# Moving the feed-forward quantisation and the split of v from VectorE to GpSimd in a fused attention and feed-forward kernel

### What is the reference?

```python
xn = layernorm(x)
# attention, causal, with a linear bias per head
q, k, v = (xn @ W).reshape(B, T, H, D) for W in (Wq, Wk, Wv)
q, k = rmsnorm(q, q_w), rmsnorm(k, k_w)
scores = einsum('bthd,bshd->bhts', q, k) / sqrt(D) - slope[h] * max(t - s, 0)
y = rmsnorm(softmax(where(t >= s, scores, -inf)) @ v, subln_w)
attn = y.transpose(0, 2, 1, 3).reshape(B, T, H * D) @ Wproj
# feed-forward with a quantised input
x_fp8 = clip(xn / input_scale, -448, 448).astype(float8_e4m3fn)
ffn = einsum('bsi,oi->bso', x_fp8.astype(f32) * input_scale, weight * weight_scale)
out = x + attn + ffn
```

### Which lines change?

The quantisation of a feed-forward tile gets buffers of its own (x_u, x_m) instead of a half of y_sq. Three of its operations run on GpSimd at the end of the head before (sum of the two parts, scaling, clipping), two on VectorE in step 0 of the head (exponent bits, rounding step), and the last two on GpSimd (add and subtract the rounding step). All splits of v move from VectorE to GpSimd, between its normalisations. ScalarE no longer waits for the quantised tile before it writes y_sq. GpSimd's clipping and scaling are divided otherwise: one operation scales, one clips on both sides. In head 0 the second mask waits for the splits of v, whose source lies in the buffer it writes.

```diff
--- before.py
+++ after.py
@@ -125,6 +125,8 @@
         wb = sb("wb", [P, KT, C], bf16)
         w8T = sb("w8T", [P, KT, C], bf16)
         xqT = sb("xqT", [P, KT, P], bf16)
+        x_u = sb("x_u", [P, KT * P])
+        x_m = sb("x_m", [P, KT * P])
 
         score_big = pb("score_big", [P, 1024])
         score_small = pb("score_small", [P, 512])
@@ -152,7 +154,11 @@
         wb_ready = sem("wb_ready")
         w8T_ready = sem("w8T_ready")
         w8T_read = sem("w8T_read")
+        ffn_scaled = sem("ffn_scaled")
         x_stepped = sem("x_stepped")
+        x_clipped = sem("x_clipped")
+        x_masked = sem("x_masked")
+        x_step_ready = sem("x_step_ready")
         xq_ready = sem("xq_ready")
         ffn_ready = sem("ffn_ready")
         ffn_added = sem("ffn_added")
@@ -201,13 +207,13 @@
         def over_heads(eng, body):
 
 
-            body(0, 0, None)
-            body(1, 1, 0)
+            body(0, 0, None, 0)
+            body(1, 1, 0, 1)
             with eng.Fori(1, H // 2 - 1) as pair:
-                body(pair * 2, 0, pair)
-                body(pair * 2 + 1, 1, None)
-            body(H - 2, 0, NT - 1)
-            body(H - 1, 1, None)
+                body(pair * 2, 0, pair, None)
+                body(pair * 2 + 1, 1, None, pair + 1)
+            body(H - 2, 0, NT - 1, None)
+            body(H - 1, 1, None, None)
 
         def scale_qk(eng, h, k):
@@ -292,7 +298,7 @@
             load_w(1, 1)
             load_wp(0, 0)
 
-            def head(h, par, tile):
+            def head(h, par, tile, after):
 
                 if not (isinstance(h, int) and h + 2 >= H):
                     sp.wait_ge(w_split, h + 1)
@@ -320,6 +326,12 @@
                 steps[0] += 1
                 ins.then_inc(pool_step, 1)
                 pool.wait_ge(pool_step, steps[0])
+
+            def then_x(ins, t, step):
+
+                ins.then_inc(x_stepped, 1)
+                pool.wait_ge(x_stepped, t * 3 + step)
+                pool.nop(nofuse=True)
 
             pool.memset(minus_half[:, :], -0.5)
             link(pool.memset(ident[:, :], 0.0))
@@ -378,6 +390,35 @@
                 past(pool, qkT_ready, n - 1)
                 scale_qk(pool, h, k)
 
+            def split_v(h, par, k):
+                n = NPAIR * h + k
+                pool.wait_ge(qkv_read, 2 * n + 2)
+                past(pool, yT_ready, 2 * (h - 1))
+                pool.nop(nofuse=True)
+                v = stage_of(h, k)[:, :, 2 * D:3 * D]
+                pool.tensor_copy(v_hi[:, par, 2 * k:2 * k + 2, :], v).then_inc(v_hi_done, 1)
+                pool.wait_ge(v_hi_done, n + 1)
+                pool.nop(nofuse=True)
+                pool.tensor_tensor(v_lo[:, par, 2 * k:2 * k + 2, :], v, v_hi[:, par, 2 * k:2 * k + 2, :].bitcast(f32),
+                                   ALU.subtract).then_inc(v_split, 1)
+
+            def clip_x(t):
+
+                tokens = slice(t * P, (t + 1) * P) if isinstance(t, int) else bass.ds(t * P, P)
+                flat = x_u[:, :].rearrange("p (k t) -> p k t", t=P)
+                then_x(pool.tensor_tensor(flat, xT_hi[:, :, tokens].bitcast(f32), xT_lo[:, :, tokens].bitcast(f32), ALU.add), t, 1)
+                then_x(pool.tensor_scalar(x_u[:, :], x_u[:, :], ffn_s[:, 1:2], 1.0, ALU.mult, ALU.mult), t, 2)
+                pool.tensor_scalar(x_u[:, :], x_u[:, :], E4M3_MAX, -E4M3_MAX, ALU.min, ALU.max).then_inc(x_clipped, 1)
+
+            def round_x(t):
+
+                pool.wait_ge(x_step_ready, t + 1)
+                past(pool, ffn_ready, t)
+                pool.nop(nofuse=True)
+                then_x(pool.tensor_tensor(x_u[:, :], x_u[:, :], x_m[:, :], ALU.add), t, 3)
+                pool.tensor_tensor(xqT[:, :, :].rearrange("p k t -> p (k t)"), x_u[:, :], x_m[:, :],
+                                   ALU.subtract).then_inc(xq_ready, 1)
+
             def norm_y(h, g, now):
 
                 pool.wait_ge(misc_read, misc_done(now, f"ss{g}"))
@@ -385,25 +426,38 @@
 
             pool.wait_ge(w_split, 1)
             split_w(1, 1)
-            for k in range(NPAIR):
-                norm_qk(0, k)
+            norm_qk(0, 0)
+            norm_qk(0, 1)
+            split_v(0, 0, 0)
+            norm_qk(0, 2)
+            norm_qk(0, 3)
+            for k in (1, 2, 3):
+                split_v(0, 0, k)
             pool.wait_ge(small_loaded, 80)
-
-            def head(h, par, tile):
+            pool.wait_ge(xT_read, 2 * KT)
+
+            def head(h, par, tile, after):
                 first, last = isinstance(h, int) and h == 0, is_last(h)
                 if not first:
                     norm_y(h - 1, 0, h)
+                if tile is not None:
+                    round_x(tile)
                 if not (isinstance(h, int) and h + 2 >= H):
                     split_w(h + 2, par)
                 if not last:
-                    norm_qk(h + 1, 0)
-                    norm_qk(h + 1, 1)
-                    norm_qk(h + 1, 2)
+                    for k in range(NPAIR - 1):
+                        split_v(h + 1, 1 - par, k)
+                        norm_qk(h + 1, k)
+                    split_v(h + 1, 1 - par, NPAIR - 1)
                 if not first:
                     norm_y(h - 1, 1, h)
                 if not last:
-                    norm_qk(h + 1, 3)
+                    norm_qk(h + 1, NPAIR - 1)
                 split_wp(h, par)
+                if after is not None:
+                    if first:
+                        pool.wait_ge(ffn_scaled, 1)
+                    clip_x(after)
 
             over_heads(pool, head)
             norm_y(H - 1, 0, H)
@@ -769,8 +823,6 @@
                     if s == 5 and not last:
                         make_bias(h + 1, 1 - par)
                     if s == 2 and not first:
-                        if tile is not None:
-                            act.wait_ge(xq_ready, tile + 1)
                         y_out(h - 1, 1)
                     if s in (2, 3, 4) and not last:
                         copy_qkv(h + 1, 2 * s - 1)
@@ -810,16 +862,6 @@
                 dve.tensor_scalar(qk_ms[:, k % 2, :], qk_ms[:, k % 2, :], 1.0 / D, EPS,
                                   ALU.mult, ALU.add).then_inc(qk_meansq, 1)
 
-            def split_v(h, par, k):
-                n = NPAIR * h + k
-                dve.wait_ge(qkv_read, 2 * n + 2)
-                past(dve, yT_ready, 2 * (h - 1))
-                v = stage_of(h, k)[:, :, 2 * D:3 * D]
-                dve.tensor_copy(v_hi[:, par, 2 * k:2 * k + 2, :], v).then_inc(v_hi_done, 1)
-                dve.wait_ge(v_hi_done, n + 1)
-                dve.tensor_tensor(v_lo[:, par, 2 * k:2 * k + 2, :], v, v_hi[:, par, 2 * k:2 * k + 2, :].bitcast(f32),
-                                  ALU.subtract).then_inc(v_split, 1)
-
             def qk_lo(h, par, k):
                 ps = first_ps(k) if isinstance(h, int) and h == 0 else job_ps(0, f"qkT{k}")
                 dve.wait_ge(qkT_hi_done, NPAIR * h + k + 1)
@@ -837,6 +879,8 @@
                 dve.wait_ge(scores_ready, n + 1)
                 if s == 0:
                     dve.wait_ge(bias_ready, h + 1)
+                if s == 1 and isinstance(h, int) and h == 0:
+                    dve.wait_ge(v_split, NPAIR)
 
                 s2, h2 = (s - 2, h) if s >= 2 else (s - 2 + NT, h - 1)
                 past(dve, pT_ready, CPH * h2 + CHUNK0[s2 + 1])
@@ -922,28 +966,15 @@
                 dve.tensor_tensor(xT_lo[:, kt, at], xT_bank(n), xT_hi[:, kt, at].bitcast(f32),
                                   ALU.subtract).then_inc(xT_read, 1)
 
-            def quantize_x(t):
-
-
-                u, m = (y_sq[:, 1, i * 2 * P:(i + 1) * 2 * P] for i in range(2))
-                tokens = slice(t * P, (t + 1) * P) if isinstance(t, int) else bass.ds(t * P, P)
-                parts = (xT_hi[:, :, tokens], xT_lo[:, :, tokens])
-
-                def then(step, ins):
-
-                    ins.then_inc(x_stepped, 1)
-                    dve.wait_ge(x_stepped, t * 6 + step)
-
-                flat = "p (k t) -> p k t"
-                then(1, dve.tensor_tensor(u.rearrange(flat, t=P), parts[0].bitcast(f32), parts[1].bitcast(f32), ALU.add))
-                then(2, dve.tensor_scalar(u, u, ffn_s[:, 1:2], E4M3_MAX, ALU.mult, ALU.min))
-                then(3, dve.tensor_scalar(u, u, -E4M3_MAX, None, ALU.max))
-                then(4, dve.tensor_scalar(m.bitcast(i32), u.bitcast(i32), 0x7F800000, None, ALU.bitwise_and))
-                then(5, dve.tensor_scalar(m, m, 2.0 ** -6, 1.5 * 2.0 ** 20, ALU.max, ALU.mult))
-                then(6, dve.tensor_tensor(u, u, m, ALU.add))
-                dve.tensor_tensor(xqT[:, :, :].rearrange("p k t -> p (k t)"), u, m, ALU.subtract).then_inc(xq_ready, 1)
-
-
+            def step_of_x(t):
+
+
+                dve.wait_ge(x_clipped, t + 1)
+                dve.tensor_scalar(x_m[:, :].bitcast(i32), x_u[:, :].bitcast(i32), 0x7F800000, None,
+                                  ALU.bitwise_and).then_inc(x_masked, 1)
+                dve.wait_ge(x_masked, t + 1)
```

(11 more changed lines are left out.)

### What does the profiler show before the change?

One profiled execution on the slowest core, in us unless ns is written; L12 is line 12 of the kernel. 1 busy time (PEld: TensorE's weight loads), 2 busy tenths in 40 slices (PEclk: granted clock), 3 DMA queues, 4 the chain that ended last, 5 costly groups with the idle time before them and its releaser, 6 DMA issues.

```text
span 568.8 us, 11934 instructions
## 1 busy us (share of the span) xinstructions
PE 533.1 (94%) x3548; PEld 495.7 (87%) x3548; DVE 478.8 (84%) x1167; ACT 376.0 (66%) x855; POOL 242.0 (43%) x263
## 2 busy tenths in 40 slices
PE   6768989999998999989999999989999899999996
PEld 2757889899998999989998999989999899999885
DVE  5878799897888969899698978989698996989865
ACT  2367758476785758667684767757586676758562
POOL 3344345353534635334552535446353354615221
PEclk9699999999999999999999999999999999999999
DMA  5100101001010010101000010100101000000002
GB/s 164 44 2 2 37 2 37 2 2 38 2 38 0 8 29 0 37 0 37 0 25 12 0 37 0 37 0 0 37 0 37 0 9 0 9 0 2 1 2 74
DMA packets 18582, 10.82 MB, mean 19 GB/s; under 512 B 2177, under 2 KB 18561, under 8 KB 18561
## 3 DMA queue, kind: packets, MB, share of 16 engines
q1 hardware_dynamic: 17568, 10.49, 6.1%
q10 hardware_dynamic: 992, 0.07, 0.1%
HBM read 9.51 MB, written 1.05 MB: 19 GB/s over the span
## 4 chain that ended last, share of the span: by engine, by line
PE 75%; DVE 16%; issue 4%; ACT 2%; DMA 1%; DVEq 0%; POOL 0%; POOLq 0%; SPq 0%
PE pT_ps L497 9%; PE qkv_ps L417 8%; PE qkv_ps L419 7%; PE qkv_ps L418 7%; PE yT_ps L419 6%; PE yT_ps L418 6%; PE yT_ps L417 6%; PE score_big L417 3%; PE misc L473 3%; PE score_big L419 3%; PE score_big L418 3%; DVE y_sq L943 2%; PE qkv_ps L526 2%; DVE probs L844 2%; PE yT_ps L526 2%
## 5 line engine op out<-in xcount | busy, mean ns | idle before, releaser
L373 POOL TENSOR_TENSOR qk_r<-qk_ms,minus_half 128x4 f32<-128x4 f32 x64 | 65.2, 1019 | 144.2 <-DVE qk_ms L810 144.2
L669 ACT ACTIVATE stage<-qkv_ps 128x384 f32<-128x384 f32 x119 | 58.6, 492 | 97.1 <-PE qkv_ps L419 96.5
L697 ACT ACTIVATE pT_hi<-pT_ps 128x384 fp32r<-128x384 f32 (+1 forms) x192 | 86.2, 483 | 46.7 <-PE pT_ps L497 43.3
L853 DVE TENSOR_TENSOR pT_lo<-pT_ps,pT_hi 128x384 fp32r<-128x384 f32 (+1 forms) x192 | 100.9, 554 | 18.0 <-ACT pT_hi L697 17.2
L689 ACT ACTIVATE probs<-probs,neg_max 128x1024 f32<-128x1024 f32 (+7 forms) x128 | 98.5, 770 | 15.9 <-DVE neg_max L844 15.9
L384 POOL TENSOR_TENSOR y_r<-y_ms,minus_half 128x4 f32<-128x4 f32 x32 | 35.1, 1096 | 159.0 <-DVE y_ms L869 159.0
L497 PE MATMUL pT_ps<-ident,probs 128*128 128x128 f32 x576 | 85.6, 276 | 13.9 <-DVE pT_lo L853 10.6
L417 PE MATMUL qkv_ps<-w_hi,xT_hi 128*128 128x384 f32 x242 | 87.6, 362 | 0.6 <-ACT stage L669 0.6
L497 PEld LDWEIGHTS pT_ps<-ident,probs 128*128 128x128 f32 x576 | 66.8, 143 | 21.0 <-DVE pT_lo L853 12.2
L419 PE MATMUL qkv_ps<-w_hi,xT_lo 128*128 128x384 f32 x242 | 82.0, 339 | 0.0
L418 PE MATMUL qkv_ps<-w_lo,xT_hi 128*128 128x384 f32 x242 | 82.0, 339 | 0.0
(11 more groups left out here) (182 smaller groups left out, 1293.4 us busy)
## 6 DMA issues: line engine op xcount, KB each, us to landing
w_raw<-in_wq SPq DMA_DIRECT2D x16, 128.0 KB, 2.2
w_raw<-in_wk SPq DMA_DIRECT2D x16, 128.0 KB, 2.3
w_raw<-in_wv SPq DMA_DIRECT2D x16, 128.0 KB, 2.3
wp_raw<-in_wproj SPq DMA_DIRECT2D x16, 128.0 KB, 2.0
acc<-in_x SPq DMA_DIRECT2D x2, 512.0 KB, 5.3
out<-acc SPq DMA_DIRECT2D x8, 128.0 KB, 1.8
w<-in_ffn_w ACTq DMA_DIRECT2D x1, 64.0 KB, 6.3
q_col<-in_q_w ACTq DMA_DIRECT2D x1, 0.5 KB, 2.9
```

The costliest lines, as they stand in the source:

```text
L373: pool.tensor_tensor(qk_r[:, k % 2, :], qk_ms[:, k % 2, :], minus_half[:, 0:4], ALU.pow).then_inc(qk_r_ready, 1)
L669: act.activation(stage_of(h, k // 2)[:, k % 2, :], qkv_bank(h, k)[:, 0:3 * D], ACT.Copy).then_inc(qkv_read, 1)
L697: act.activation(pT_hi[g][:, a:b, r * P:(r + 1) * P], pT_ps[(CHUNK0[s] + k) % 2][:, 0:(b - a) * P].rearrange("p (j t) -> p j t", t=P), ACT ...
L853: dve.tensor_tensor(pT_lo[g][:, a:b, r * P:(r + 1) * P], pT_ps[(CHUNK0[s] + k) % 2][:, 0:(b - a) * P].rearrange("p (j t) -> p j t", t=P), ...
```

### What were the times without the change?

| | |
|---|---|
| time, median of 3 runs | 569.12 us (568.81 to 570.03) |
| span of the profiled execution | 568.8 us |
| its mean granted TensorE clock | 0.989 |
| PE (TensorE matmul) busy | 533.1 us, 94% |
| DVE (VectorE) busy | 478.8 us, 84% |
| ACT (ScalarE) busy | 376.0 us, 66% |
| POOL (GpSimd) busy | 242.0 us, 43% |

### What happened to the run time?

New time over old: 0.9776, so faster.

The changed kernel took 556.70 us (556.56 to 556.98) against 569.43 us (568.81 to 570.03) for the kernel before beside it: ratio 0.9776, 95% interval 0.9764 to 0.9787, so 12.7 us faster. The forecast was 553 us with a range of 549 to 559 us. The profiled execution went from a span of 568.8 us to one of 554.7 us, 14.1 us less. The profiled execution of the kernel before is a long one: nine other executions of it have spans of 567.1 to 568.5 us, with a median of 567.6 us, and the four of the changed kernel have 554.4 to 554.9 us. By the medians the spans differ by 13.0 us, so some 1 us of the 14.1 us is no effect of the change.

What follows compares the result with a forecast made beforehand. The prediction took TensorE to bound the middle heads, with 1.95 us idle in heads with a tile, mostly behind VectorE's quantisation. It summed 569.1 - 15.6 - 1.3 + 1.0 to about 553 us, range 549 to 559 us.

Steps and rivals of the forecast that it cites:

- the three terms judged below: Terms of the sum: 15.6 us gained in eight heads with a tile, 1.3 us in head 0, 1.0 us allowed as loss.
- The bound: Middle heads: TensorE bounds them; without a tile 32.03 us, busy throughout; with one 34.61 us, 1.95 us idle.
- seven quantisation steps ahead of pT_lo: Heads with a tile: most of TensorE's 1.95 us idle is waiting for pT_lo, queued on VectorE behind these steps.
- Eight heads: Heads with a feed-forward tile: the 1.95 us idle in each should nearly vanish, 8 x 1.95 = 15.6 us.
- Head 0: Before the second mask: subtractions of three splits on VectorE, 0.43 us each, leave the path, 1.3 us gained.
- What GpSimd gives back: GpSimd's added work: 4.6 us per head for splits of v, some 4 us per tile; 1 us allowed in all.
- the tight place: Last pair: its qk_n ends at 226.94 us, 0.5 us before its transpose starts; an earlier VectorE was said to help.
- The strongest way to a slower kernel: GpSimd delivers pairs late or slows VectorE: TensorE stalls 1.5 us in 15 heads, 22 us, giving 576 us; slower 0.05.

### Why the forecast held, and which of its terms were off

**The bound was read rightly.** The forecast said that a head without a feed-forward tile (32.03 us, TensorE busy throughout) could gain nothing, and that a head with one (34.61 us) had 1.95 us of TensorE idle, most of it behind VectorE's quantisation. Six heads with a tile went from a mean of 34.63 to 32.55 us, 12.5 us, and the first such head gave 1.9 us more. TensorE's wait for pT_lo, the low part of the transposed probabilities, fell from 10.6 to 0.7 us, and its wait for yT_lo, the low part of y, from 4.2 us to nothing. The changed kernel took 556.70 us against 569.43 us. It lies 3.7 us above the forecast of 553 us: the three terms judged below were too favourable by 1.2, 0.5 and 0.8 us, 2.5 us together, and no trace settles the rest.

**The main cause is the length of VectorE's burst ahead of pT_lo, and 2.1 us of it were a collision.** The forecast put the stall down to seven quantisation steps ahead of pT_lo in VectorE's queue. That is only half of it. Together, in one burst, they took 4.8 us, of which 2.1 us were no work: the two steps that ran while GpSimd split the weights of a later head took 0.80 and 2.01 us, and 0.30 and 0.42 us in head 14, where no weights are split. The burst without these 2.1 us is 2.7 us, which stalls TensorE hardly at all. The change leaves two steps of 0.29 us each on VectorE there. With nothing changed but GpSimd's weight split put ahead of its normalisation of y, so that it runs before the quantisation, all steps ran at their short times, heads with a tile took 32.52 us, and the kernel took 555.43 us, a gain of 14.0 us against the 12.7 us of the change. With the burst then made 5.0 us long by repeated work, heads with a tile took 34.8 us again and the kernel 573.5 us. So TensorE is stalled by the length of VectorE's burst, and the burst of the kernel before was too long because of the overlap. The change would have taken the stall away for either reason; that the seven steps alone would not have made one is what the forecast missed.

The Trainium skill, page "SBUF — State Buffer", section "Who interferes with whom", has it that VectorE and GpSimd share a pair of ports, that a VectorE instruction with two SBUF inputs contends with a GpSimd instruction that reads SBUF, and that the second one to issue blocks until the first is done. For the long step the trace agrees: it adds two SBUF operands, started at 240.59 us, after the start of GpSimd's subtraction for the weights' low part at 240.48 us, and ended at 242.60 us, 0.29 us after that one's end. It is not so for every such pair: VectorE's subtraction for the low part of v, of two SBUF operands too, kept its 0.42 us when it started at 223.30 us, while GpSimd raised mean squares to the power -1/2 (128x4, from 223.04 to 224.13 us). The step of 0.80 us has one SBUF operand and grew all the same, from 239.76 us on, during GpSimd's cast of the weights; no run separates why.

**Eight heads were counted, seven had the stall.** The forecast took the 1.95 us of one head eight times, 15.6 us. Head 14, the eighth with a tile, took 32.49 us before and 32.67 us after. The seven others gave 14.4 us, 2.08 us each in the later six rather than 1.95 us. Reading one more head of the trace would have shown both the number and the cause.

**Head 0 gave less.** 1.3 us were forecast for three subtractions that leave the path ahead of the second mask; head 0 went from 27.66 to 26.83 us, 0.8 us. With the splits of v moved alone it took 26.86 us, with the quantisation moved alone 27.65 us, so the gain is theirs. The room was smaller than the forecast took it to be: it went by a stretch from 30 to 62 us, but in head 0 (39.15 to 66.81 us) TensorE waited only 0.7 us for VectorE, which is gone, and 3.0 us for ScalarE, which stays. Up to the first mask another 0.7 us went; with only GpSimd's later weight splits reordered and nothing changed up to there, the first mask came 0.3 us earlier too (38.86 us), so a part of it is the spread between executions, and no run isolates the rest.

**What GpSimd gives back was named and sized too small.** The forecast saw the tight place, the last pair of q and k, which came 0.5 us ahead of its transpose, and allowed 1 us in all, hoping that an earlier VectorE would help. It did not help: in head 5 the split of the last pair of v waits for ScalarE's copy, and from there GpSimd has 4.35 us of work with hardly a pause (215.95 to 220.30 us), the end of which is 0.05 us ahead of the transpose. Heads without a tile went from 32.04 to 32.30 us, 1.6 us over six, and head 14 lost 0.2 us. With the quantisation moved and the splits of v left on VectorE these heads took 32.02 us and the kernel 554.15 us, 2.5 us less than with both parts. The move of v alone made the kernel 1.8 us faster (567.60 against 569.41 us), because of head 0 and because it freed yT_lo from a split ahead of it in heads with a tile. That split was itself made long by a collision: the cast of v took 1.11 us there instead of 0.29 us, beside GpSimd's scaling of q and k. Beside the other part of the change, which ends the wait for yT_lo too, moving v costs: it gains 0.8 us in head 0 and loses 0.3 us in each head without a tile.

**The strongest way to a slower kernel did not come about.** It was a stall of 1.5 us in each of 15 heads, from GpSimd working in order or slowing VectorE while both run. The first mechanism is there, with 0.26 us per head without a tile instead of 1.5 us. The second was at work in the kernel before, where it made VectorE's burst too long; after the change VectorE's scaling of the mean squares grows from 0.17 to at most 0.66 us, and no wait of TensorE for it stands in the trace.

What stays open: which rule decides whether an instruction of VectorE grows beside one of GpSimd. That the profiled spans differ by 14.1 us and the medians of the times by 12.7 us is in the main the choice of execution: the median span of nine others of the kernel before is 567.6 us, and that of the profiled one 568.8 us.

### What carries over to other kernels?

When one instruction of a fixed shape has a shortest time far below its median or its longest, look at what another engine does in the same microseconds before you count it as work: here putting GpSimd's weight split some 10 us earlier in each head was worth 14 us, more than taking 64 us of busy time off VectorE. Then ask whether anyone waits behind the grown instruction. When a change has two parts, ask of each what wait it ends; the second part here took load from an engine that, with the first part in place, hardly held anything up and put it on an engine with 0.5 us of margin. And check a cost per stage in more than one stage, above all in the last, where some of the neighbours' work is missing.

### What did the runs show of the hardware beyond what was expected?

- VectorE's addition of two SBUF operands of 128x256 float32 took 0.42 us alone and 2.01 us when it started during GpSimd's 1.83 us subtraction of two SBUF operands; its scalar operation on one SBUF operand took 0.30 us alone and 0.80 us during GpSimd's cast. In the same trace the subtraction with one operand in PSUM (pT_lo) shows no such growth: its 32 instances of 128x256 took 0.42 us on average, most of them beside GpSimd. VectorE's cast of 128x256 elements of v took 0.29 us at the median and 1.11 us when it started 0.07 us after GpSimd's scaling of q and k (128x512).
- The same split of 128x256 elements into high and low part costs 0.29 + 0.43 us on VectorE and 0.40 + 0.74 us on GpSimd (medians). The Trainium skill, page "GPSIMD Engine Reference", section "4.1 Engine selection", has two-input operations at about half VectorE's rate there and one-input ones roughly at line rate; the traces show 1.7 times for the subtraction, near that, and 1.4 times for the cast, further from it.
- The even loss per head with a tile hid the cause: a burst of 2.7 us on VectorE left TensorE idle 0.08 us of 32.52 us, and with v's splits on VectorE each microsecond from 2.7 to 5.0 us cost one.
